# Second attention, second batch: one exponential for two heads, scores issued in pairs

**Trace summary.** One profiled execution on the slowest core, in us unless ns is written; L12 is line 12 of the kernel. 1 busy time (PEld: TensorE's weight loads), 2 busy tenths in 40 slices (PEclk: granted clock), 3 DMA queues, 4 the chain that ended last, 5 costly groups with the idle time before them and its releaser, 6 DMA issues.

```text
span 1250.6 us, 18488 instructions
## 1 busy us (share of the span) xinstructions
PE 1156.1 (92%) x6272; PEld 788.8 (63%) x6276; DVE 731.9 (59%) x2037; ACT 594.0 (47%) x1497; POOL 208.3 (17%) x262
## 2 busy tenths in 40 slices
PE   5989988988999977999999999999999999999999
PEld 4644454523267554666667668877777777776877
DVE  3878726847234279889898853434444444446574
ACT  2735562677832223555555542415555555555140
POOL 3240022521500412010100012010212021110000
PEclk9979999999999999999999999999999999999999
DMA  9001100050222500000000020220000000000001
GB/s 262 4 3 48 49 30 1 23 165 1 85 68 87 179 0 18 13 14 13 10 9 9 9 79 15 81 84 9 26 18 17 18 26 18 18 9 2 0 1 34
DMA packets 26896, 48.66 MB, mean 39 GB/s; under 512 B 3774, under 2 KB 20126, under 8 KB 25734
## 3 DMA queue, kind: packets, MB, share of 16 engines
q1 hardware_dynamic: 24070, 38.13, 9.6%
q0 software_dynamic: 2736, 9.37, 2.6%
HBM read 40.36 MB, written 9.19 MB: 40 GB/s over the span
## 4 chain that ended last, share of the span: by engine, by line
PE 73%; DVE 16%; ACT 6%; issue 4%; POOL 1%; DMA 1%; SPq 0%; ACTq 0%; DVEq 0%; POOLq 0%
PE bank L1137 9%; PE bank L1128 8%; PE bank L1321 8%; PE bank L1132 4%; PE bank L1366 4%; PE bank L1235 4%; PE bank L1316 4%; PE bank L1196 3%; PE bank L1474 2%; PE bank L1041 2%; PE bank L1030 2%; ACT PT L1687 2%; PE bank L1525 2%; PE bank L1492 2%; DVE R L2306 2%
## 5 line engine op out<-in xcount | busy, mean ns | idle before, releaser
L2273 DVE CUSTOM_DVE_ANT_0 bank<-bank,mask_row 128x128 f32<-128x128 f32 (+3 forms) x256 | 126.8, 496 | 147.4 <-PE bank L1128 147.0
L1568 ACT COPY R<-bank 128x512 f32<-128x512 f32 (+5 forms) x175 | 95.2, 555 | 218.6 <-PE bank L1137 123.6
L1716 ACT ACTIVATE R<-bank,nm 128x128 f32<-128x128 f32 (+3 forms) x256 | 136.3, 532 | 115.9 <-DVE nm L2273 114.7
L1128 PE MATMUL bank<-R 128*128 128x512 f32 (+3 forms) x384 | 135.7, 438 | 3.0 <-DVE R L2306 3.0
L1568 ACT COPY PT<-bank 128x128 f32<-128x128 f32 (+3 forms) x256 | 108.5, 425 | 22.8 <-PE bank L1132 22.7
L1132 PE MATMUL bank<-identf,R 128*128 128x128 f32 x640 | 112.3, 274 | 7.1 <-DVE R L2290 6.8
L1132 PEld LDWEIGHTS bank<-identf,R 128*128 128x128 f32 x640 | 79.3, 141 | 38.4 <-DVE R L2290 21.0
L1137 PE MATMUL bank<-PT,R 128*128 128x512 f32 (+3 forms) x256 | 74.7, 435 | 5.9 <-ACT PT L1568 5.9
L1687 ACT ACTIVATE PT<-bank 128x512 f32<-128x512 f32 x128 | 66.5, 608 | 14.1 <-PE bank L1030 14.1
L1137 PEld LDWEIGHTS bank<-PT,R 128*128 128x128 f32 x256 | 47.5, 189 | 35.1 <-issue 15.4
L2175 DVE TENSOR_REDUCE W<-bank 128x1 f32<-128x128 f32 (+3 forms) x128 | 57.0, 486 | 17.9 <-PE bank L907 17.0
(11 more groups left out here) (373 smaller groups left out, 2526.0 us busy)
## 6 DMA issues: line engine op xcount, KB each, us to landing
W<-in_wq SPq DMA_DIRECT2D x32, 128.0 KB, 2.0
W<-in_wo SPq DMA_DIRECT2D x2, 2048.0 KB, 8.0
W<-in_egu SPq DMA_DIRECT2D x1, 2816.0 KB
W<-in_wk SPq DMA_DIRECT2D x20, 128.0 KB, 2.1
R<-xg SPq DMA_DIRECT2D x5, 512.0 KB, 4.6
yg<-R SPq DMA_DIRECT2D x5, 512.0 KB, 3.1
W<-in_wa SPq DMA_DIRECT2D x2, 1024.0 KB, 5.3
W<-in_wb SPq DMA_DIRECT2D x2, 1024.0 KB, 7.2
```

Source lines behind the costliest of these rows:

```text
L1128: return mm(PS[u % 4][:, 0:n], q[:, t * P:n], k[:, 0:n], start=True, stop=True)
L1568: return nc.scalar.copy(dst, src)
L1716: return fn(Pr[c][:, 0:n], PS[c][:, 0:n], ACT.Exp, scale=-1.0, bias=nm[:, c:c + 1], accum_out=esum[:, c:c + 1])
L2273: return dve.tensor_tensor_reduce(out=s[:, 0:n], in0=s[:, 0:n], in1=mask_row[:, SEQ - n:SEQ], scale=-1.0, scalar=-MASKED, op0=ALU.add, op1 ...
```

**Old kernel.**

| what | us |
|---|---|
| time, median of 3 runs | 1250.79 (1249.23 to 1251.48) |
| profiled execution, its own time | 1252.46 |
| its span in the profile | 1250.6 |
| TensorE busy in the span | 1156.1 (92%) |
| VectorE busy | 731.9 (59%) |
| ScalarE busy | 594.0 (47%) |
| in the stretch 326 to 332 us: TensorE busy / ScalarE busy | 5.49 / 5.29 of 6.00 |
| the line of the exponentials (L1687), 128 of 128x512 | 66.5, mean 0.608 |

**Reference program.**

```python
q, k, v = rms_norm(x @ q_kernel), rms_norm(x @ k_kernel), x @ v_kernel
...                                   # rotary embedding of q and k
logits  = einsum('btkgh,bskh->bkgts', q * H ** -0.5, k)
probs   = softmax(logits, axis=-1)
encoded = einsum('bkgts,bskh->btkgh', probs, v)
return encoded @ out_kernel
```

**Patch.** From score 64 on (the second batch) the scores use four banks as two pairs. Banks 0 to 3 are declared as two tensors of two neighbouring banks, and the exponential of two heads is one instruction that reads 128x1024 from such a pair. Scores wait by pairs for the exponential of the pair before the last one, and the program order of TensorE becomes scores up to 4s + 7, the values of step s, scores up to 4s + 9. The router's counting matmuls, which used bank 3, go to bank 5. The first batch keeps single banks and single exponentials.

```diff
--- before.py
+++ after.py
@@ -118,7 +118,9 @@
         erec = sb("erec", [P, 4])
         den = sb("den", [P, TPB, GH])
 
-        PS = [ctx.enter_context(nc.psum_tensor(f"bank{i}", [P, 512], F32)) for i in range(8)]
+        PAIRS = [ctx.enter_context(nc.psum_tensor(f"bank{2 * i}{2 * i + 1}", [P, 2, 512], F32)) for i in range(2)]
+        PS = [PAIRS[i // 2][:, i % 2, :] for i in range(4)] + \
+             [ctx.enter_context(nc.psum_tensor(f"bank{i}", [P, 512], F32)) for i in range(4, 8)]
 
 
         V_all = R2[:, 0:4096].rearrange("p (m h e) -> p m h e", m=NT, e=32)
@@ -365,6 +367,10 @@
 
 
         TILES = B * TPB
+        N_SINGLE1 = UNITS1 // 2 * TPB * GH
+
+        def score_bank1(n):
+            return n % 3 if n < N_SINGLE1 else (n + 2) % 4
 
 
         KV3_STEPS = {1: ("q", 0), 3: ("k", 0), 4: ("v", 0), 5: ("q", 1), 6: ("k", 1), 7: ("v", 1)}
@@ -1026,8 +1032,9 @@
                         if n % (NG * TPB * GH) == 0:
                             pe.wait_ge(stk_act, 2 * NT + TPB)
                             pe.wait_ge(stk_dve, 2 * NT + STACKS_A + STACKS_B * b)
-                        pe.wait_ge(cb["pb_ready"], n + 1 + GH - 3)
-                        mm(PS[n % 3][:, :], kstk[0:KQ, g, b * SEQ + j * P:b * SEQ + (j + 1) * P],
+                        if n < N_SINGLE1 or n % 2 == 0:
+                            pe.wait_ge(cb["pb_ready"], n + 1 + GH - (2 if n == N_SINGLE1 else 3))
+                        mm(PS[score_bank1(n)][:, :], kstk[0:KQ, g, b * SEQ + j * P:b * SEQ + (j + 1) * P],
                            qstk[0:KQ, g * GH + h, b * SEQ:(b + 1) * SEQ], start=True, stop=True).then_inc(cb["st_ps"], 1)
                     issued[0] = max(issued[0], upto + 1)
 
@@ -1051,7 +1058,7 @@
 
                 def ranks():
 
-                    dst = PS[3][:, 0:NT * E].rearrange("p (m e) -> p m e", e=E)
+                    dst = PS[5][:, 0:NT * E].rearrange("p (m e) -> p m e", e=E)
                     pe.wait_ge(ld["attn1"], 64)
                     pe.wait_ge(comb_ready, 2)
                     mm(dst, tri_b, comb[:, :, :], start=True, stop=False)
@@ -1059,13 +1066,13 @@
                         mm(dst[:, m + 1:, :], one_b, comb[:, m:m + 1, :].broadcast_to([P, NT - 1 - m, E]),
                            start=False, stop=m == NT - 2)
                     for m in range(NT):
-                        ins = mm(PS[3][:, NT * E:NT * E + E], one_b, comb[:, m, :], start=m == 0, stop=m == NT - 1)
+                        ins = mm(PS[5][:, NT * E:NT * E + E], one_b, comb[:, m, :], start=m == 0, stop=m == NT - 1)
                     ins.then_inc(rank_ps, 1)
 
                 pe.sem_inc(cb["pv_ps"], 2)
                 pe.sem_inc(cb["tk_ps"], 2)
                 for s in range(UNITS1 * TPB):
-                    scores(s * GH + 6)
+                    scores(s * GH + (6 if (s + 1) * GH < N_SINGLE1 else 7))
                     values(s)
                     scores(s * GH + 9)
                     if s % TPB == 0 and s > 0:
@@ -1681,10 +1688,16 @@
                 act.sem_inc(cb["pb_ready"], 4)
                 for s in range(UNITS1 * TPB):
                     act.wait_ge(cb["pv_ps"], s + 1)
-                    for h in range(GH):
+                    single = s * GH < N_SINGLE1
+                    for h in range(0, GH, 1 if single else 2):
                         n = s * GH + h
-                        act.wait_ge(cb["st_ps"], n + 1)
-                        fn(PT[:, s % 2, h, :], PS[n % 3][:, :], ACT.Exp, scale=HD ** -0.5).then_inc(cb["pb_ready"], 1)
+                        if single:
+                            act.wait_ge(cb["st_ps"], n + 1)
+                            fn(PT[:, s % 2, h, :], PS[n % 3][:, :], ACT.Exp, scale=HD ** -0.5).then_inc(cb["pb_ready"], 1)
+                        else:
+                            act.wait_ge(cb["st_ps"], n + 2)
+                            fn(PT[:, s % 2, h:h + 2, :], PAIRS[score_bank1(n) // 2][:, :, :], ACT.Exp, scale=HD ** -0.5)\
+                                .then_inc(cb["pb_ready"], 2)
                     if s == 4:
                         ln_copy(1, (2, 3))
                     elif s == 5:
@@ -2060,8 +2073,8 @@
                 def on(k):
                     return rt[:, k, :, :]
 
-                count = PS[3][:, NT * E:NT * E + E]
-                rank = PS[3][:, 0:NT * E].rearrange("p (m e) -> p m e", e=E)
+                count = PS[5][:, NT * E:NT * E + E]
+                rank = PS[5][:, 0:NT * E].rearrange("p (m e) -> p m e", e=E)
                 blocks, upto, first = rs[:, 0, :], rs[:, 1, :], rs[:, 2, :]
                 dve.wait_ge(ld["attn1"], 64)
                 dve.wait_ge(rank_ps, 1)
```

**Predicted.** The prediction took a loop through TensorE and ScalarE, now spanning two steps, to bound the second attention's second batch. Sixteen steps gain 0.31 us each, 5.0 us, less 1 us for transposes: 4 us, so 1246.8 us, range 1244.8 to 1249.6.

**Outcome.** Change in run time: -0.26%.

The changed kernel took 1247.26 us (median of 22 runs, 1244.42 to 1251.75) against 1250.68 us (22 runs) for the kernel before: a ratio of 0.9974 with a 95% interval of 0.9966 to 0.9982, about 3.4 us less by the medians.

A forecast was written before the change was run, and what follows sets the result against it.

The forecast's parts named there:

- The loop: Second attention's second batch: 2.23 us to scores two steps on, then 1.95 us of exponentials; 4.18 us, 2.09 us a step.
- The long exponential: On ScalarE in the second batch: one exponential of 1,024 columns takes 1.05 us, two in a row about 1.95 us.
- The transposes: Finished units of the second batch: 0.44 us, four times, no longer hide wholly; 1 us taken off the gain.
- each engine's own need: Second batch: TensorE or ScalarE by itself needs about 1.9 us a step, less than the loop's 2.09 us.
- a margin of about 0.8 us: Experts behind the attention: sorted rows land near 344.8 us, TensorE turns them about 345.6; further gain would begin to wait.
- The slower way out: Second batch: an exponential across two banks at 1.45 us makes the loop 2.57 us a step, about 1253.5 us; chance 0.05.

**Why the prediction was right.**

The forecast was 1246.8 us, faster by 4 us; measured were 1247.26 us, faster by 3.4 us (ratio 0.9974, interval 0.9966 to 0.9982).

**The main cause, shown.** Before, three accumulator banks let the scores run so little ahead that each step of the second batch was one closed loop: the step's last exponential, one score, the values, one more score, that score's exponential: 2.40 us a step, in which ScalarE stood idle for 0.33 us and TensorE, in three steps of four, for 0.26 us. With a fourth bank, and the order and the single exponentials of before, a unit of four steps fell from 9.60 to 8.72 us and the attention by 2.95 us. With the fourth bank and scores in pairs, but single exponentials, the unit fell to 8.51 us and the attention by 4.13 us. The change itself gave 8.62 us and 3.69 us.

**The loop was read rightly.** The forecast said that the wait would span two steps: 2.23 us from a step's last exponential to scores two steps on, then two long exponentials in 1.95 us, 2.09 us a step. With three of four transposes left out the loop is bare in the trace: 0.04 + 0.61 + 1.00 + 0.55 us on TensorE with 0.11 us of hand-overs behind, then 0.36 + 0.56 + 1.03 us of exponentials, 4.25 us for two steps, 2.13 us a step. The long exponential, estimated at 1.05 us from single-bank ones, took 1.02 us. The Trainium skill's page "ScalarE: Activation LUTs" (section "What ACT_TABLE_LOAD costs") gives 186 ns plus 0.833 ns an element for an activation with immediate scale and bias, which is an estimate of 1.04 us for 1,024 columns and 0.61 us for 512; the trace agrees, with medians of 1.022 and 0.607 us, and shows it for an operand that lies in two neighbouring banks.

**The transposes were priced too high.** 1 us was taken off for the transposes of finished units, four sets of 0.44 us. With three transposes of four left out of three sets, the attention became 0.37 us shorter, 0.12 us a set, and the one transpose left in each showed no cost; that makes an estimate of 0.5 us for four sets. The loop, in turn, was 0.04 us a step longer than forecast, 0.6 us over sixteen steps. By luck the two errors nearly cancel: 4 us were forecast, 3.69 us show in the attention.

**A limit that was only half seen.** The forecast put each engine's own need at about 1.9 us a step and the loop, at 2.09 us, above both. But TensorE's own need is 0.97 us of scores and 0.99 us of values a step and 0.44 us of transposes a unit, 8.28 us a unit or 2.07 us a step: as much as the forecast loop. In the trace TensorE is busy for 8.47 us of a unit's 8.62, so the change leaves almost nothing for a further one on the waits. With single exponentials in the new order it is busy for 8.47 of 8.51 us, and the chain through a unit runs over TensorE alone.

**What the words of the change do not say.** The exponential of two heads in one instruction is not what pays. With it, but with the old order of scores, the attention became 7.27 us longer than before (1261.39 us, ratio 1.0076); without it, in the new order, the attention was 0.44 us shorter than with it. Long exponentials save ScalarE some time (3.90 us for two steps, against 8.17 us for four with single ones in the same order). But a long one can start only when the scores of both heads are there, 0.65 us after the scores begin, where a single one starts after 0.42 us; so the loop through ScalarE is longer with it. That reason for the 0.44 us is argued from the traces of both kernels; no run took it apart further.

**The stage behind took the gain.** The forecast saw a margin of about 0.8 us before the experts would wait for their sorted rows, unless the scatter ended earlier. It did: the rows were asked for 2.5 us earlier, mostly since GpSimd no longer waited 1.59 us for a finished unit, and TensorE turned them right after the attention. The slower way out, an exponential over two banks at 1.45 us, did not come: it took 1.02 us.

**What to carry to other kernels.**

Where two engines idle in turns and the chain passes through both in most steps, count the buffers between them before making either engine's instructions cheaper: here one more accumulator bank brought 2.95 us by itself, against 3.69 us for the whole change. An instruction that takes two buffers at once saves its fixed cost, but it starts only when both are filled and frees both only at its end. Here it did not pay even in the good order (the attention was 0.44 us shorter without it), and with one of its two inputs issued behind the next long piece of work it cost 7.27 us against the kernel before. Then look at what the faster stage hands on: here the load behind it moved up with it, and it need not have.

**What the runs showed of the hardware.**

An exponential that reads 128x1024 from two neighbouring banks took 1,017 to 1,026 ns over 32 instructions: 0.81 ns for each column beyond the 607 ns of 512 columns in one bank. The second bank cost nothing extra that the trace shows. Two such in a row take 1.94 us, and the second starts about 0.1 us before the first ends.

What a pair of score matmuls adds to the chain depends on what stands before it: 0.60 to 0.61 us behind a wait, 0.54 to 0.55 us behind the values, 0.43 us behind transposes. Four in one piece behind the values take 0.97 us.

TensorE's granted clock fell to half at places that differ between the two profiled executions in work that the change does not touch: the mean of the output projection's stretch was 0.85 before and 1.00 after, that of the third attention's start 0.94 and 0.82, worth 1.5 and 2.0 us. A change of 3 us is of that size; here it was read from the length of its own stretch, at a granted clock of 1.00, and from the medians of 22 runs.
